# Attention scores in half of the array: 54 or 55 contracted rows, heads on alternating 64-row halves

## The chip, the cores and the metric

One Trainium2 chip, one core. The metric is device time of the whole program in microseconds (us), lower is better. TensorE is the matmul engine, VectorE, ScalarE and GpSimd are the other compute engines, SyncE only issues transfers here. SBUF is the on-chip memory with 128 partitions, PSUM the accumulator memory in which matmul results land.

## What is computed

Two transformer layers on x of shape (4, 512, 288), 16 heads of 18 columns each. Layer 0 normalises q and k per head and ends in a dense MLP; layer 1 has no head normalisation and ends in a mixture of four experts. The attention of either layer, cut to what matters:

```python
qkv = (modulate(ln(x)) @ w_qkv + b_qkv).reshape(B, N, 3, 16, 18).transpose(2, 0, 3, 1, 4)
q, k, v = qkv                               # layer 0: q = ln(q) * g_q, k = ln(k) * g_k
attn = softmax(einsum('bhqd,bhkd->bhqk', q, k) * 18 ** -0.5)
o = einsum('bhqk,bhkd->bhqd', attn, v)      # then @ w_proj + b_proj, gate, residual, MLP
```

## The kernel before

The kernel runs setup, attention 0, MLP 0, attention 1, MLP 1 one after the other. Attention walks over the 4 batches; a batch has 4 groups of heads (`g`), a group 4 heads (`j`), and the 512 tokens are 4 tiles of 128 (`i`). So a group has 16 score steps `n = 4 i + j`. The first three batches also prepare the next one ("prepares"): its transposes, its q, k and v, and the stacks described below. Batches are called first, loop (two of them) and last.

Scores need more precision than one reduced-precision matmul gives, so q and k are each split in a high and a low part, and a stack `STK{g}` holds, for each head, three blocks of 18 rows: (q high, k high), (q low, k high), (q high, k low). One matmul over these 54 rows gives the score. Row 54 (`M_ROW`) holds the negated row maximum on the q side and 1.0 on the k side, so the same matmul subtracts the maximum. A stack has `KS_ROWS` = 96 rows; rows 55 to 95 are zero, and every score matmul contracts all 96.

Each score is made twice. `max_scores` (L488) writes scores with q stationary for the group *ahead* into `ps_max`, a ring of three PSUM banks; VectorE takes the row maximum (`maxima`, L841). `exp_scores` (L498) writes transposed scores of the present group into `ps_ring`, a ring of two banks; ScalarE takes the exponential (L674) into `probs`. TensorE's program is in order: for each `i`, the four steps exp, max, exp, max, then `values` of tile `i-1` (L513: the weights V are 19 columns wide, and the four heads of a group go to four 32-partition strips of `ps_out`), then two more exp and max pairs, then a filler, if the slot has one: transposes for x, q, k or the output (L437), `qkv` (L469), `project` (L482). At the end of a group `max_rows` (L506) transposes the 16 columns of maxima, ScalarE copies them to `neg_max_rows` (L648), and SyncE's queue moves them to row `M_ROW` (`max_row`, L1112, semaphore `m_loaded`). TensorE starts the next group only then.

The stacks are filled by SyncE too. q and k of a group are transposed to 72 rows (18 by 4 heads), ScalarE writes the high parts into `src` (L640, `qk_hi`), VectorE the low parts (L836, `qk_lo`), and `stacks` (L1105) issues six transfers of 72 rows of 2 KB. `src` exists once: `qk_hi` of a group waits until the stack before it has landed. SyncE's queue is in order. In a preparing batch it issues: stack 3 of this batch (its q and k are transposed after `i` = 2 of group 0), the maxima of group 1, those of group 2, stack 0 of the next batch, maxima, stack 1 (transposed after `i` = 1 of group 3), maxima, stack 2. After each `max_row` the row `M_ROW` of the used stack is set back to zero by a small transfer (L1126), since `max_scores` contracts it as well. The stacks are cleared by GpSimd (`clear_stacks`, L292 and L293) at the start.

Of the kernel before, what the change touches and what calls it, by code (L numbers as in the profile page):

```python
# [28 lines left out]
KS_ROWS = 96  # L29
M_ROW = 3 * HD  # L30

# [254 lines left out]
def clear_stacks(pool, S, rows_zero):  # L286


    pool.memset(f(S["zero_row"][:, :]), 0.0).then_inc(rows_zero, 1)
    pool.wait_ge(rows_zero, 1)  # L290
    for g in range(NG):
        pool.memset(f(S[f"STK{g}"][:, 0, :, :]), 0.0)  # L292
        pool.memset(f(S[f"STK{g}"][:, 1, :, :]), 1.0).then_inc(rows_zero, 1)  # L293


def attention(nc, sem, sb, pb, L, S):
# [11 lines left out]
    with ctx:  # L308
# [25 lines left out]
        QKN = t("QKN", [P, TB, 2 * NG, HD, HG])  # L334
# [4 lines left out]
        zero_row = S["zero_row"]  # L339

# [68 lines left out]
        FIRST_LOADS = 16 * 2 * len(PARTS)  # L409
        LOADS = 16 * (2 * len(PARTS) + 1)  # L410
# [14 lines left out]
        def _(pe):  # L425
# [25 lines left out]
            def qk_transposes(where, g):  # L451
                for s_, name in enumerate("qk"):
                    transposes(f"{name}{g}", where, GC,
                               lambda i: QKN[:, i, NG * s_ + g, :, :].rearrange("p d j -> p (d j)"))

# [30 lines left out]
            def max_scores(g, j, i):  # L486

                pe.matmul(ps_max[:, (i * HG + j) % MAX_RING, :], STK[g][:, 0, j, P * i:P * i + P],  # L488
                          STK[g][:, 1, j, :], start=True, stop=True).then_inc(max_full, 1)

            def exp_scores(b, g, n):

                i, j = divmod(n, HG)
                if n >= RING:
                    pe.wait_ge(ring_done, events(b, g) + (n - RING + 1))
                elif n == 0:
                    pe.wait_ge(ring_done, events(b, g))
                pe.matmul(ps_ring[:, n % RING, :], STK[g][:, 1, j, P * i:P * i + P],  # L498
                          STK[g][:, 0, j, :], start=True, stop=True).then_inc(ring_full, 1)
# [9 lines left out]
            def values(b, g, i):  # L509

                for j in range(HG):
                    pe.wait_ge(ring_done, events(b, g) + (HG * i + j + 1))
# [4 lines left out]
            def batch(section, b):  # L517
                where, nb = (section, b), b + 1
                prepares, projects = section != "last", section != "first"
                for g in range(NG):  # L520
                    ahead = (g + 1) % NG
                    has_ahead = g < NG - 1 or prepares
                    pe.wait_ge(m_loaded, b * (16 * NG) + (16 * g + 16))
                    for i in range(TB):
                        for j in range(HG):
                            n = HG * i + j
                            exp_scores(b, g, n)
                            if has_ahead:
                                if n == 0:
                                    pe.wait_ge(loaded[ahead],  # L530
                                               (nb if ahead == 0 else b) * LOADS + FIRST_LOADS)
# [3 lines left out]
                                max_scores(ahead, j, i)  # L535
# [44 lines left out]
            for i in range(TB):  # L580
                for j in range(HG):
                    if i * HG + j >= MAX_RING:
                        pe.wait_ge(max_done, i * HG + j - MAX_RING + 1)
                    max_scores(0, j, i)
# [12 lines left out]
        def _(act):  # L597
# [25 lines left out]
            def squares(nb, i):  # L623
                if head_norm:
# [3 lines left out]
                    act.activation(qk_sq[:, :].rearrange("p (g j d) -> p g d j", j=HG, d=HD),  # L628
# [14 lines left out]
            def max_rows(event, n_groups):  # L643

                if not isinstance(n_groups, int) or n_groups >= 1:
                    act.wait_ge(m_loaded, n_groups * 16)
# [15 lines left out]
            def batch(section, b):  # L662
# [4 lines left out]
                for g in range(NG):  # L667
                    for i in range(TB):
                        if i >= 2:
                            act.wait_ge(pv_done, b * (NG * TB) + (TB * g + i - 1))  # L670
                        for j in range(HG):
                            n = HG * i + j
# [50 lines left out]
        def _(dve):  # L723
# [52 lines left out]
            def qkv(where, nb, i):  # L776
# [4 lines left out]
                dst = (qk[:, i % 2, :].rearrange("p (g j d) -> p g j d", j=HG, d=HD) if head_norm  # L781
                       else QKN[:, i, :, :, :].rearrange("p g d j -> p g j d"))
                cut = HALF // GC
# [3 lines left out]
                heads = lambda ap: ap.rearrange("p (g j d) -> p g j d", j=HG, d=HD)  # L787
# [4 lines left out]
                dve.tensor_tensor(dst[:, cut:2 * NG], heads(ps_shared[:, kb, 0:rest]),  # L792
# [29 lines left out]
            def head_gain(nb, i):  # L822

                dve.wait_ge(cen_scaled, nb * TB + (i + 1))
                for s_ in range(2):
                    half = QKN[:, i, NG * s_:NG * s_ + NG, :, :]
                    gn = dve.tensor_tensor(half, half,  # L827
                                           S["gain"][:, s_, :].unsqueeze(1).unsqueeze(3)
                                           .to_broadcast([P, NG, HD, HG]), ALU.mult)
# [9 lines left out]
            def maxima(n, done):  # L839
                dve.wait_ge(max_full, done + (n + 1))  # L840
                dve.reduce_max(neg_max[:, (n % HG) * TB + n // HG:(n % HG) * TB + n // HG + 1],  # L841
# [140 lines left out]
        def _(pool):  # L982
# [20 lines left out]
            def centre(where, nb, i):  # L1003
# [3 lines left out]
                    qk[:, i % 2, :].rearrange("p (g j d) -> p g j d", j=HG, d=HD),  # L1007
                    h_mean[:, i, :].rearrange("p (g j) -> p g j", j=HG).unsqueeze(3)
                    .to_broadcast([P, 2 * NG, HG, HD]),
                    ALU.subtract).then_inc(cen_done, 1)  # L1010

            def scale_heads(where, nb, i):

                n = nb * TB + (i + 1)
                if where[0] != "before":
# [11 lines left out]
                    h_rstd[:, :].rearrange("p (g j) -> p g j", j=HG).unsqueeze(3)  # L1027
                    .to_broadcast([P, 2 * NG, HG, HD]),
# [67 lines left out]
        def _(sp):  # L1096
            def stacks(where, g):
# [5 lines left out]
                for at, parts in enumerate(PARTS):  # L1103
                    for s_, part in enumerate(parts):
                        sp.dma_start(f(STK[g][HD * at:HD * at + HD, s_, :, :]), f(src[:, part, :])  # L1105
                                     ).then_inc(loaded[g], 16)

            def max_row(g, n):
# [3 lines left out]
                sp.dma_start(f(STK[g][M_ROW:M_ROW + 1, 0, :, :]), f(neg_max_rows[:, :])  # L1112
                             ).then_inc(m_loaded, 16)

            def batch(section, b):
# [3 lines left out]
                for g in range(NG):  # L1119
# [19 lines left out]
            if l > 0:  # L1139
                sp.wait_ge(rows_zero, 2)  # L1140
            stacks(("before", None), 0)
            if l > 0:
                sp.wait_ge(rows_zero, 1 + NG)
# [532 lines left out]
def build(nc, A, out):  # L1676
    outer = ExitStack()
    with outer:
# [48 lines left out]
        def attention_stacks(ctx, l):  # L1727
            S["zero_row"] = sb(ctx, f"zero_row{l}", [NH, P], F32R)
            for g in range(NG):
                S[f"STK{g}"] = sb(ctx, f"STK{g}_{l}", [KS_ROWS, 2, HG, NB], F32R)  # L1730
# [43 lines left out]
```

## Time and profile before

| | |
|---|---|
| median of 3 runs | 1640.86 us (1633.59 to 1643.44) |
| profiled execution, first to last instruction | 1636.6 us; no other time of this execution is given, and the span lies between the lowest and the highest of the three runs |
| mean granted TensorE clock | 0.896 of full speed |
| TensorE matmul busy | 1345.1 us, 82% |
| TensorE weight load busy | 977.6 us, 60% (overlaps the matmuls) |
| VectorE, ScalarE, GpSimd busy | 974.7, 611.9, 320.4 us |
| transfers | 60.74 MB |

Busy time of a matmul counts its way through the pipeline, so back-to-back matmuls overlap in it; the distance from start to start is what one costs in a stream. PE is TensorE, PEld its weight loads, DVE VectorE, ACT ScalarE, POOL GpSimd, SPq SyncE's queue. In a row, "96\*128" is contracted rows by weight columns, "x8" the number of merged instructions, and the bracket the idle time of the engine before them and what ended it. A matmul of fp32 operands appears as two.

### The profile page before, as it was taken

How to read it: one execution, taken by the hardware profiler on the slowest of the kernel's cores; microseconds unless marked ns; L12 is line 12 of the kernel's file. 1: busy time of each engine (PE TensorE's matmuls, PEld its weight loads, DVE VectorE, ACT ScalarE, POOL GpSimd, SP SyncE). 2: the span in 40 equal slices, each digit the busy share in tenths (PEclk: the TensorE clock that was granted, in tenths of full speed). 3: DMA queues.
4: the chain of work that ended last, by engine and by line, in shares of the span. 5: the costliest groups of instructions: out<-in, count | busy, mean ns of one | idle time of the engine just before them, and what ended most of it. 6: DMA issues, size and time to landing. Idle time of an engine off the chain costs nothing. (4 is left out here: it accounts for less than half of the span.)

```text
span 1636.6 us, 20800 instructions
## 1 busy us (share of the span) xinstructions
PE 1345.1 (82%) x7033; PEld 977.6 (60%) x7033; DVE 974.7 (60%) x1882; ACT 611.9 (37%) x1046; POOL 320.4 (20%) x200
## 2 busy tenths in 40 slices
PE   6468788888784998488898888859986998799998
PEld 1335454454443898355464544358885897789887
DVE  2757667576546655476666665465577446644545
ACT  1225455555554331244645455544321222122221
POOL 3405326254011310500001010110155002200000
PEclk9659889899896999779899998969987999899999
DMA  6031120211204000231213122030022000000000
GB/s 218 27 66 23 30 60 9 58 22 40 49 2 126 1 1 1 65 66 23 44 23 67 22 44 44 1 102 1 1 73 65 8 0 26 18 0 0 15 14 29
DMA packets 36258, 60.74 MB, mean 37 GB/s; under 512 B 4611, under 2 KB 19060, under 8 KB 36190
## 3 DMA queue, kind: packets, MB, share of 16 engines
q1 hardware_dynamic: 36190, 59.87, 14.2%
q8 instruction: 38, 0.62, 0.2%
q14 instruction: 30, 0.25, 0.1%
HBM read 28.67 MB, written 2.41 MB: 19 GB/s over the span
## 5 line engine op out<-in xcount | busy, mean ns | idle before, releaser
L841 DVE TENSOR_REDUCE neg_max_a<-ps_max 128x1 f32<-128x512 f32 x512 | 324.6, 682 | 112.9 <-PE ps_max L488 111.5
L674 ACT ACTIVATE probs_a<-ps_ring 128x512 f32<-128x512 f32 x512 | 282.5, 595 | 236.3 <-PE ps_ring L498 230.9
L1638 PE MATMUL ps_y<-W_m,HHI_m 128*128 128x288 f32 x1440 | 299.3, 301 | 38.7 <-DVE HLO_m L1530 38.5
L1622 PE MATMUL ps_h<-XS_m,W_m 128*128 (+3 forms) x1260 | 321.5, 400 | 4.9 <-DVE W_m L1458 4.9
L1390 ACT ACTIVATE G_m<-ps_h,b1T 128x512 f32<-128x512 f32 x180 | 123.2, 688 | 464.6 <-PE ps_h L1622 462.7
L498 PE MATMUL ps_ring<-STK 96*128 96x512 f32 x512 | 247.3, 486 | 55.7 <-DMA STK<-neg_max_rows_a 37.7
L1638 PEld LDWEIGHTS ps_y<-W_m,HHI_m 128*128 128x128 f32 x1440 | 242.3, 193 | 58.0 <-DVE HLO_m L1530 45.8
L1622 PEld LDWEIGHTS ps_h<-XS_m,W_m 128*128 128x128 f32 (+1 forms) x1260 | 233.8, 192 | 48.5 <-issue 5.3
L488 PE MATMUL ps_max<-STK 96*128 96x512 f32 x512 | 231.0, 462 | 0.2
L498 PEld LDWEIGHTS ps_ring<-STK 96*128 96x128 f32 x512 | 106.1, 208 | 202.2 <-ACT probs_a L674 128.0
L1528 DVE CAST HHI_m<-G_m 128x512 fp32r<-128x512 f32 x180 | 89.2, 495 | 230.5 <-ACT G_m L1390 230.3
L1638 PE MATMUL ps_y<-W_m,HLO_m 128*128 128x288 f32 x720 | 215.4, 299 | 0.0
L513 PE MATMUL ps_out<-probs_a,V_a 128*19 128x512 f32 x1024 | 142.2, 621 | 0.0
L1530 DVE TENSOR_TENSOR HLO_m<-G_m,HHI_m 128x512 fp32r<-128x512 f32 x180 | 137.4, 763 | 6.2
L1638 PEld LDWEIGHTS ps_y<-W_m,HLO_m 128*128 128x128 f32 x720 | 138.4, 192 | 0.0
L488 PEld LDWEIGHTS ps_max<-STK 96*128 96x128 f32 x512 | 112.3, 220 | 26.6 <-DVE neg_max_a L841 14.2
L469 PE MATMUL ps_shared<-Wqkv,XS_a 128*128 128x432 f32 (+1 forms) x448 | 100.4, 378 | 10.2 <-DVE XS_a L773 6.5
L469 PEld LDWEIGHTS ps_shared<-Wqkv,XS_a 128*128 128x128 f32 (+1 forms) x448 | 88.9, 201 | 23.6 <-ACT XS_a L621 7.4
L836 DVE TENSOR_TENSOR src_a<-ps_shared,src_a 72x512 fp32r<-72x512 f32 x64 | 41.3, 682 | 61.6 <-ACT src_a L640 61.3
L437 PE MATMUL ps_shared<-ident,QKN_a 128*72 128x128 f32 x256 | 38.2, 297 | 47.2 <-DVE QKN_a L827 24.8
L1048 POOL TENSOR_TENSOR xn_a<-xn_a,gates 128x1152 f32<-128x1152 f32 x6 | 15.8, 2636 | 268.8 <-DVE xn_a L871 268.8
L1021 POOL TENSOR_TENSOR h_rstd_a<-h_v_a,neg_half 128x32 f32<-128x32 f32 x12 | 65.4, 5453 | 1.0
(172 smaller groups left out, 1188.7 us busy)
## 6 DMA issues: line engine op xcount, KB each, us to landing
STK<-src_a SPq DMA_DIRECT2D x192, 144.0 KB
raw_m<-in_L_cond_w SPq DMA_DIRECT2D x18, 576.0 KB, 3.9
X<-in_x SPq DMA_DIRECT2D x1, 2304.0 KB, 15.4
gates<-mod_rows SPq DMA_DIRECT2D x4, 576.0 KB, 5.3
out<-X SPq DMA_DIRECT2D x4, 576.0 KB, 3.0
raw_m<-in_L_cond_w SPq DMA_DIRECT2D x14, 144.0 KB, 2.6
wm_s<-in_L_cond_w_mod SPq DMA_DIRECT2D x1, 1728.0 KB
wm_s<-in_L_cond_w_adaln SPq DMA_DIRECT2D x1, 1728.0 KB
```

Of the source, the lines that this page charges most:

```text
L469: mm = pe.matmul(ps[:, 0:HALF], XS[0:r, x, P * i:P * i + P], Wqkv[0:r, w, HALF * h:HALF * h + HALF], start=(n == 0), stop=(n == len(PAIRS) ...
L488: pe.matmul(ps_max[:, (i * HG + j) % MAX_RING, :], STK[g][:, 0, j, P * i:P * i + P], STK[g][:, 1, j, :], start=True, stop=True).then_inc(m ...
L498: pe.matmul(ps_ring[:, n % RING, :], STK[g][:, 1, j, P * i:P * i + P], STK[g][:, 0, j, :], start=True, stop=True).then_inc(ring_full, 1)
L513: mm = pe.matmul(ps_out[32 * j:32 * j + HD + 1, :], V[:, i, HG * g + j, :], probs[:, i % 2, j, :], start=(i == 0), stop=(i == TB - 1))
L674: act.activation(probs[:, i % 2, j, :], ps_ring[:, n % RING, :], ACT.Exp, scale=SCALE).then_inc(ring_done, 1)
L841: dve.reduce_max(neg_max[:, (n % HG) * TB + n // HG:(n % HG) * TB + n // HG + 1], ps_max[:, n % MAX_RING, :], AX, negate=True).then_inc(ma ...
L1021: pool.tensor_tensor(h_rstd[:, :], h_v[:, :], S["neg_half"][:, :], ALU.pow).then_inc(h_rstd_done, 1)
L1390: act.activation(G[:, c % 3, :], ps_h[:, c % 3, :], ACT.Gelu_apprx_tanh, bias=S["b1T"][l][:, NHC * e + c:NHC * e + c + 1]).then_inc(gelu_d ...
L1528: dve.tensor_copy(HHI[:, c % 3, :], G[:, c % 3, :]).then_inc(h_hi, 1)
L1530: dve.tensor_tensor(HLO[:, c % 3, :], G[:, c % 3, :], f(HHI[:, c % 3, :]), ALU.subtract).then_inc(h_lo, 1)
L1622: mm = pe.matmul(ps_h[:, c % 3, :], W1[e % n_slots][0:r, w, P * c:P * c + P], XS[0:r, x, bass.ds(b * NB, NB)], start=(m == 0), stop=(m == ...
L1638: mm = pe.matmul(ps_y[:, k, 0:C], h[:, c % 3, cols], w2[:, w, c, :], start=(c == 0 and m == 0), stop=(c == NHC - 1 and m == 2))
```

## The change

The stack becomes a tensor of all 128 partitions, with two heads per half: heads 0 and 1 of a group in rows 0 to 54, heads 2 and 3 in rows 64 to 118. A score matmul now contracts only 54 rows (max) or 55 rows (exp) of one half. The order of heads and of exp and max is such that successive score matmuls alternate between the halves. Each of the six transfers of a stack becomes two of 36 rows, and the transfer of the maxima becomes two. Since `max_scores` no longer reads `M_ROW`, the transfers that zero it are gone, and so are the clears of the q side. TensorE waits for the stack of the group ahead before its first exp instead of after it. The layout of `QKN` has two heads innermost instead of four.

```diff
             def max_scores(g, n):
+                i, at = divmod(n, HG)
+                half, jj = divmod(MAX_HEADS[at], PER_HALF)
+                rows = slice(64 * half, 64 * half + M_ROW)
+                pe.matmul(ps_max[:, n % MAX_RING, :], STK[g][rows, 0, jj, P * i:P * i + P],
+                          STK[g][rows, 1, jj, :], start=True, stop=True).then_inc(max_full, 1)
             def exp_scores(b, g, n):
-                i, j = divmod(n, HG)
+                i, at = divmod(n, HG)
+                half, jj = divmod(EXP_HEADS[at], PER_HALF)
+                rows = slice(64 * half, 64 * half + M_ROW + 1)
...
+        EXP_HEADS, MAX_HEADS = (0, 2, 1, 3), (2, 0, 3, 1)
...
-                            exp_scores(b, g, n)
+                            if n == 0 and has_ahead:
+                                pe.wait_ge(loaded[ahead],
+                                           (nb if ahead == 0 else b) * LOADS + FIRST_LOADS)
+                            if j % 2 == 0:
+                                exp_scores(b, g, n)
                             if has_ahead:
...
-                                max_scores(ahead, j, i)
+                                max_scores(ahead, n)
+                            if j % 2:
+                                exp_scores(b, g, n)
...
-                        sp.dma_start(f(STK[g][HD * at:HD * at + HD, s_, :, :]), f(src[:, part, :])
-                                     ).then_inc(loaded[g], 16)
+                        for half in range(HALVES):
+                            row = 64 * half + HD * at
+                            sp.dma_start(f(STK[g][row:row + HD, s_, :, :]),
+                                         f(src[36 * half:36 * half + 36, part, :])
+                                         ).then_inc(loaded[g], 16)
...
-                sp.dma_start(f(STK[g][M_ROW:M_ROW + 1, 0, :, :]), f(neg_max_rows[:, :])
-                             ).then_inc(m_loaded, 16)
+                for half in range(HALVES):
+                    row = 64 * half + M_ROW
+                    sp.dma_start(f(STK[g][row:row + 1, 0, :, :]),
+                                 f(neg_max_rows[8 * half:8 * half + 8, :])).then_inc(m_loaded, 16)
...
-                    if prepares:
-                        sp.dma_start(f(STK[g][M_ROW:M_ROW + 1, 0, :, :]), f(zero_row[:, :])
-                                     ).then_inc(loaded[g], 16)
...
-                S[f"STK{g}"] = sb(ctx, f"STK{g}_{l}", [KS_ROWS, 2, HG, NB], F32R)
+                S[f"STK{g}"] = sb(ctx, f"STK{g}_{l}", [P, 2, PER_HALF, NB], F32R)
```

With `EXP_HEADS` and `MAX_HEADS` the order of four steps is exp head 0 (lower half), max 2 (upper), max 0 (lower), exp 2 (upper), exp 1 (lower), max 3 (upper), max 1 (lower), exp 3 (upper).

## Rows read from the trace of the kernel before

**Rows 1.** Windows of the trace by stage: both attentions, then the last MLP.
```profile
113.00:500.00 387.00, 317.86 (x1555) 184.62 (x1555) 247.64 (x434) 202.32 (x363) 127.30 (x63) 0.91 0.15 33
710.50:1056.00 345.50, 299.46 (x1505) 174.23 (x1507) 217.27 (x365) 186.07 (x348) 26.90 (x15) 0.93 0.17 37
...
1056.00:1637.00 581.00, 511.71 (x2948) 456.78 (x2944) 325.34 (x658) 139.66 (x204) 80.39 (x48) 0.93 0.08 25
```

**Rows 2.** The page's costliest groups: the row maxima and the exponentials.
```profile
L841 DVE TENSOR_REDUCE neg_max_a<-ps_max 128x1 f32<-128x512 f32 x512 | 324.6, 682 | 112.9 <-PE ps_max L488 111.5
L674 ACT ACTIVATE probs_a<-ps_ring 128x512 f32<-128x512 f32 x512 | 282.5, 595 | 236.3 <-PE ps_ring L498 230.9
```

**Rows 3.** Timeline, all engines, one period without filler (start, duration in us).
```profile
461.86 0.50 PE L498 MATMUL ps_ring<-STK 96*128 96x512 f32 x1
...
462.20 0.40 PE L488 MATMUL ps_max<-STK 96*128 96x512 f32 x1
...
462.40 1.09 ACT L674 ACTIVATE probs_a<-ps_ring 128x512 f32<-128x512 f32 x2 [1.05 <-PE ps_ring L498]
462.44 0.40 PE L498 MATMUL ps_ring<-STK 96*128 96x512 f32 x1
...
462.64 2.48 DVE L841 TENSOR_REDUCE neg_max_a<-ps_max 128x1 f32<-128x512 f32 x4 [0.64 <-PE ps_max L488]
...
463.05 0.51 PE L498 MATMUL ps_ring<-STK 96*128 96x512 f32 x1
...
463.63 0.41 PE L498 MATMUL ps_ring<-STK 96*128 96x512 f32 x1
...
464.19 1.05 PE L513 MATMUL ps_out<-probs_a,V_a 128*19 128x512 f32 x8
...
465.18 0.50 PE L498 MATMUL ps_ring<-STK 96*128 96x512 f32 x1
```

**Rows 4.** Timeline: two score matmuls at the lower of the two clocks.
```profile
192.22 0.63 PE L488 MATMUL ps_max<-STK 96*128 96x512 f32 x1
...
192.64 0.63 PE L498 MATMUL ps_ring<-STK 96*128 96x512 f32 x1
```

**Rows 5.** Timeline: a block of four score matmuls between a filler and the values.
```profile
876.38 1.04 PE L437 MATMUL ps_shared<-ident,QKN_a 128*72 128x128 f32 x8
877.17 0.47 PE L498 MATMUL ps_ring<-STK 96*128 96x512 f32 x1
...
878.25 1.05 PE L513 MATMUL ps_out<-probs_a,V_a 128*19 128x512 f32 x8
```

**Rows 6.** Windows of one loop batch, exp matmuls alone (PE, PEld, clock, DMA).
```profile
800.80:814.10 13.30, 6.45 (x12) 2.86 (x12) 0.79 0.30 67
814.10:826.90 12.80, 1.77 (x4) 0.75 (x4) 1.00 0.33 72
826.90:851.50 24.60, 6.96 (x16) 3.00 (x16) 1.00 0.01 1
```

**Rows 7.** Timeline of SyncE's queue: stacks, then maxima.
```profile
402.38 5.01 SPq L1105 DMA_DIRECT2D STK<-src_a  x6
408.79 0.57 SPq L1112 DMA_DIRECT2D STK<-neg_max_rows_a  x1
...
426.30 4.89 SPq L1105 DMA_DIRECT2D STK<-src_a  x6
431.32 0.56 SPq L1112 DMA_DIRECT2D STK<-neg_max_rows_a  x1
```

**Rows 8.** Timeline: TensorE's first exp matmul after that transfer of maxima.
```profile
436.07 0.77 PE L498 MATMUL ps_ring<-STK 96*128 96x512 f32 x1 [6.16 <-DMA STK<-neg_max_rows_a]
```

**Rows 9.** The transfers of maxima: who waited (us, times), and issue to landing.
```profile
PE ps_ring L498: 37.7, 17
DMA to landing us min/median/max: 1.8/3.3/4.7
```

**Rows 10.** Window while a stack is moved (clock, busy share of 16 DMA engines, GB/s).
```profile
405.00:406.00 1.00, 1.00 (x10) 0.15 (x9) 0.87 (x2) 0.43 (x1) 0.00 (x0) 1.00 0.55 152
```

More of the change, by code:

```diff
@@ L333, in attention @@
         h_rstd = t("h_rstd", [P, 2 * NH])
-        QKN = t("QKN", [P, TB, 2 * NG, HD, HG])
+        QKN = t("QKN", [P, TB, 2 * NG * HALVES, HD, PER_HALF])
         v_in = t("v_in", [P, TB, C])
@@ L497, in exp_scores @@
                     pe.wait_ge(ring_done, events(b, g))
-                pe.matmul(ps_ring[:, n % RING, :], STK[g][:, 1, j, P * i:P * i + P],
-                          STK[g][:, 0, j, :], start=True, stop=True).then_inc(ring_full, 1)
+                pe.matmul(ps_ring[:, n % RING, :], STK[g][rows, 1, jj, P * i:P * i + P],
+                          STK[g][rows, 0, jj, :], start=True, stop=True).then_inc(ring_full, 1)
             def max_rows(n_groups, before):
@@ L509, in values @@
             def values(b, g, i):
-                for j in range(HG):
-                    pe.wait_ge(ring_done, events(b, g) + (HG * i + j + 1))
+                for at, j in enumerate(EXP_HEADS):
+                    pe.wait_ge(ring_done, events(b, g) + (HG * i + at + 1))
                     mm = pe.matmul(ps_out[32 * j:32 * j + HD + 1, :], V[:, i, HG * g + j, :],
@@ L579, in _ @@
             pe.wait_ge(loaded[0], FIRST_LOADS)
[L580 to L584, printed above, removed]
+            for n in range(SCORES):
+                if n >= MAX_RING:
+                    pe.wait_ge(max_done, n - MAX_RING + 1)
+                max_scores(0, n)
             max_rows(1, None)
@@ L670, in batch @@
                             act.wait_ge(pv_done, b * (NG * TB) + (TB * g + i - 1))
-                        for j in range(HG):
-                            n = HG * i + j
+                        for at, j in enumerate(EXP_HEADS):
+                            n = HG * i + at
                             act.wait_ge(ring_full, events(b, g) + (n + 1))
@@ L791, in qkv @@
                 rest = QKW - HALF
-                dve.tensor_tensor(dst[:, cut:2 * NG], heads(ps_shared[:, kb, 0:rest]),
+                dve.tensor_tensor(dst[:, cut:2 * NG * HALVES], heads(ps_shared[:, kb, 0:rest]),
                                   heads(bias[:, HALF:QKW]), ALU.add).then_inc(qk_done if head_norm else qkn_done, 1)
@@ L825, in head_gain @@
                 for s_ in range(2):
-                    half = QKN[:, i, NG * s_:NG * s_ + NG, :, :]
+                    half = QKN[:, i, NG * HALVES * s_:NG * HALVES * (s_ + 1), :, :]
                     gn = dve.tensor_tensor(half, half,
                                            S["gain"][:, s_, :].unsqueeze(1).unsqueeze(3)
-                                           .to_broadcast([P, NG, HD, HG]), ALU.mult)
+                                           .to_broadcast([P, NG * HALVES, HD, PER_HALF]), ALU.mult)
                 gn.then_inc(qkn_done, 1)
```

51 lines of the change are left out of this document (22 added, 29 removed).

## Prediction

> **What bounds the kernel now.** I first cut the trace into stages. The change touches only the two attentions, 387 and 346 us; the last MLP alone has 581 us that stay as they are [rows 1]. In both attentions matmuls are busy for 82 to 87% of the time, VectorE for about 63%, ScalarE for about 53%: no engine is full, so the next view is the timeline, to see what hands over to what. Three regimes show.
>
> One: the plain period, which has no filler. It takes 465.18 - 461.86 = 3.32 us. A score matmul costs 0.24 us from start to start (462.20 to 462.44), 0.34 behind the values. The third exp matmul starts only at 463.05: its bank is free when the first exponential is over. Two exponentials take 1.09 us, so one takes 0.54; the four maxima take 2.48 of the 3.32 us. Both engines idle for about 1 us a period, since TensorE puts its eight score matmuls and then the values (0.99 us) in line [rows 3]. The row maxima and exponentials wait for TensorE for most of their idle time over the whole run too [rows 2].
>
> Two: where a filler stands beside the scores. There the rings have drained, and four score matmuls cost 1.08 us from filler to values [rows 5]: TensorE is the bound.
>
> Three: stretches in which SyncE's queue is the bound. A stack is issued in 4.9 to 5.0 us, six times 0.83, and while it moves, 0.55 of 16 DMA engines are busy, as if nine were full: the data, not the issue, sets the pace. The maxima stand behind it: stack issued from 426.30, maxima issued at 431.32 [rows 7, 10], and TensorE, idle for 6.16 us, starts the group at 436.07 [rows 8]. That is 9.8 us from the first issue, whatever TensorE does in the meantime. This pattern comes three times in each of the six preparing batches and once in each last batch, 20 times; 17 such waits of the matmuls sum to 37.7 us [rows 9]. In a loop batch of 90 us of layer 1 the first 13.3 us (12 exp matmuls) are free of this pattern, the next 12.8 us (4) are under it, and the 24.6 us of group 1 (16) are free again [rows 6]; groups 2 and 3 have eight free ones each by the same timeline, so 44 of 64 are free.
>
> **The change, part by part.** *Two halves at once.* The gain rests on an exp and a max matmul running together. The trace has no two row halves; the nearest row is the values matmuls, which use column strips: eight instructions in the 0.99 us until the next work starts, 0.12 apiece [rows 3]. So strips do run together. A weight load of a wide matmul must still go ahead of each: eight transposes with their loads fit in 0.79 us (876.38 to 877.17), about 0.10 each [rows 5]. I take 0.26 us for a pair against 0.46 to 0.48, a gain of 0.20; bounds 0 (no overlap) and 0.24 (complete).
> The Trainium skill (TensorE: Matmul & The Clock Gate, Part 3, measured speedup) gives 3.07 times for four row tiles; by its efficiency of 77% two tiles would make a pair 0.31 us and the gain 0.17. No run here shows it yet.
>
> How much of that arrives depends on the regime. At filler blocks all of it: 22 pairs of a loop batch lie there (6 in group 0, 12 in group 1, 2 each in groups 2 and 3), 22 x 0.20 = 4.4 us. At the lower clock (1.2 of 2.4 GHz) a matmul costs 0.42 us [rows 4], a pair 0.85, and would cost what an exponential costs then, 0.60: 0.25 for about 6 pairs, 1.5 us. At a group's start the two banks and the exponential set the rhythm; only the tail shrinks. There, and in the plain period, the third exp still comes at 1.19 us (463.05), the fourth at about 1.73, when the second exponential is over (2 x 0.54 + 0.54 + 0.1), and since its max partner now goes before it, the values follow 0.31 later, at 2.04 instead of 2.33 [rows 3]: 0.29 per period, with three group starts 0.9 us. Sum 6.8 us a batch, 41 for six. In the last batches about ten periods are free, mostly plain: 4 us each, 8 for two. Gross gain 49 us. VectorE's four maxima (2.48 us) fit into 3.03.
>
> *Switches.* Fillers and scores both used the whole array height; now each filler has a switch before and after. The nearest rows are scores to values and back: 0.32 us instead of 0.24 going in, 0.34 instead of 0.24 coming out [rows 3], so 0.1 each, bounds 0 and 0.2. About 8 fillers per preparing batch lie in free stretches: 16 x 0.1 x 6 = 10 us, with the last batches 11; bounds 0 and 22.
> The Trainium skill (TensorEngine Tiling (Array Packing), Key Properties) says that changing the tiling mode drains the engine, which speaks against this change. The rows agree that a change costs something; taking the drain as what a wide matmul's 0.40 us of duration exceeds its pitch of 0.24, 0.16 each, would make this term 18 us.
>
> *Transfers.* A stack is now 12 issues of half the rows, with the same bytes. An issue of 72 pieces takes 0.83 from start to start, one of 16 takes 0.56 [rows 7]; between them 36 pieces give about 0.64, with the gap 0.70. Twelve take 8.4 us, which is longer than the 6.8 us or so of data behind them, so the issue becomes the pace. Then come two transfers of maxima, the second starting near 9.1, landing 1.8 us later at the least [rows 9]: 10.9 against 9.8 us, +1.1. Twenty places: 22 us. The lower bound is 0.3 each (data still the pace, one more small transfer), the upper one no cheaper issue at all: 12 x 0.83 = 10.0, then 0.7 and 1.8, 12.5 us, +2.7. Where no stack stands ahead (after group 1), the extra 0.6 us falls under the projection's matmuls. The zeroing transfer stood behind the maxima, nothing waited for it: nothing won. `qk_hi` waits for the stack before it, so the output transposes at the end of group 3 shift by the same 1.1 us, in parallel with the maxima and counted with them. At each attention's start the first stack and the first maxima are exposed: 2 x (1.1 + 0.6), 3 us.
>
> *Clock.* TensorE gains idle time in the queue-bound stretches and fills less in the free ones, so some group starts will fall to the lower clock that were at the upper (in the 24.6 us of group 1 the granted clock was 1.00 [rows 6]). With paired matmuls a start at the lower clock costs about 0.5 us more; I put 6 us for a dozen, bounds 0 and 15.
>
> *The rest.* Waiting for the next stack before the first exp costs nothing: that stack was issued at least a group earlier. Shorter clears on GpSimd and the other innermost stride of `QKN` lie beside other work; bounds -4 and +2, taken as 0.
>
> Sum against the profiled span: 49 gained; 11 + 22 + 3 + 6 = 42 lost; net -7, 1636.6 to about 1630. From the median of the runs, 4 us above the span, the forecast is 1634 us, the same within what can be measured: about 1% is what a measurement of this kernel can tell from no change.
>
> **The rivals.** *Overlap wins (chance 0.25).* Switches and clock cost nothing and the DMA engines still set the pace of a stack: 49 - 6 - 1 = 42 gained, 1599 us. For it: strips overlap well in the values, and the DMA engines are the pace today. Against: issues double.
>
> *The queue decides (0.20), slower.* If an issue costs 0.83 us however few pieces it has, each of 20 starts loses 2.7, 54 us, the two beginnings 7: 49 - 54 - 7 - 11 - 6 = -29, 1670 us. It decides from about 0.73 us an issue on: there each of the 20 places loses 1.4 us and the beginnings 4 together, all that the gain leaves after switches and clock. For it: the six issues of a stack differ by nothing from one another, which looks like a fixed price. Against: smaller transfers in the same queue are issued in 0.56.
>
> *The halves don't overlap (0.18), slower.* Then a pair keeps 0.46 to 0.48 us, only the costs stay: 11 + 22 + 3 = 36, 1677 us. This is the case in which the change does not do what it says. For it: no row shows two wide matmuls together. Against: the column strips.
>
> **How the numbers follow.** The forecast has 0.37, with a range of its own of 1618 to 1650 (gain per pair 0.17 to 0.24, transfer +0.7 to +1.5). Eight in ten asks for most of the others: 1598 to 1674. Faster by over 1% (below 1624): the first rival and a tenth of the forecast's cases, 0.35. Slower by over 1% (above 1657): most of the last two rivals, 0.33. Within: 0.32.
>
> **What would show it.** Pairs: exp and max starting within 0.1 us of each other, pair to pair 0.25 us at filler blocks; plain period 3.0 instead of 3.32. Switches: filler to scores 0.1 us longer. Transfers: 12 issues in 8.4 us; first issue to the group's first exp 10.9 instead of 9.8; waits on maxima up from 37.7 us. Clock: mean of the attentions a little below 0.91 and 0.93. The prediction is wrong if pairs start 0.24 apart, if an issue stays at 0.83, or if the clock falls inside groups where only half the rows are used.

## The result, and the profile after

The change made the kernel slower. Its median is 1703.2 us (1699.1 to 1706.0, four runs), the kernel before ran in 1639.1 beside it (1633.6 to 1643.4), and the ratio is 1.040 (95% interval 1.038 to 1.043). The forecast was 1634 us with a range to 1674, so the time lies 29 us above the upper end. The profiled executions span 1636.6 and 1703.4 us, and the mean granted clock of TensorE fell from 0.896 to 0.849 (1.0 is the upper level, 2.4 GHz, and 0.5 the lower, 1.2 GHz).

The first view cuts the span of the kernel after into the two attentions and the last MLP, as [rows 1] do for before. The columns are length, busy time of PE, PEld, DVE, ACT and POOL with instructions, granted clock, share of 16 DMA engines, GB/s.

```profile
111.00:533.00 422.00, 314.54 (x1551) 157.20 (x1552) 243.76 (x433) 201.57 (x363) 123.09 (x63) 0.78 0.08 30
747.00:1122.00 375.00, 287.56 (x1510) 142.91 (x1511) 212.36 (x365) 184.98 (x346) 26.71 (x15) 0.84 0.09 34
1122.00:1703.40 581.40, 512.17 (x2945) 457.08 (x2940) 325.67 (x658) 139.12 (x202) 80.44 (x48) 0.93 0.08 25
```

The attentions are 35 and 30 us longer, with the clock at 0.78 and 0.84, and the MLP is as long as it was. The DMA engines move about the same bytes in 0.08 and 0.09 of their time, where it was 0.15 and 0.17 [rows 1]. A finer cut is by groups: I define a group as the time from its first exp matmul to the next group's first one, read from the timeline (the last group of an attention ends with its last values). The table sums the eight groups of each number (two layers, four batches):

| us | group 0 | group 1 | group 2 | group 3 | all 32 |
|---|---|---|---|---|---|
| before | 209.2 | 196.4 | 165.8 | 150.1 | 721.5 |
| after | 225.0 | 206.8 | 176.7 | 177.0 | 785.5 |

Of the 66.8 us between the spans 64.0 lie inside the groups; the first group starts 1.9 us earlier, and the two MLPs with what lies around them are 3.5 and 1.2 us longer. Group 3 carries most, 26.9 us, and group 1, which I had called free of the queue, is 10.4 us longer and not shorter.

*Did the halves work together?* The timeline after: first the scores around a filler, which answer to [rows 5], then one plain period, which answers to [rows 3].

```profile
446.15 0.50 PE L500 MATMUL ps_ring<-STK 55*128 55x512 f32 x1
...
446.50 0.40 PE L500 MATMUL ps_ring<-STK 55*128 55x512 f32 x1
446.82 1.07 PE L433 MATMUL ps_shared<-ident,QKN_a 128*72 128x128 f32 x8
447.82 0.49 PE L500 MATMUL ps_ring<-STK 55*128 55x512 f32 x1
...
448.49 1.05 PE L515 MATMUL ps_out<-probs_a,V_a 128*19 128x512 f32 x8
...
493.89 0.50 PE L500 MATMUL ps_ring<-STK 55*128 55x512 f32 x1
...
493.90 0.73 PE L488 MATMUL ps_max<-STK 54*128 54x512 f32 x2
...
494.23 0.40 PE L500 MATMUL ps_ring<-STK 55*128 55x512 f32 x1
...
495.08 0.49 PE L500 MATMUL ps_ring<-STK 55*128 55x512 f32 x1 [0.45 <-ACT probs_a L678]
...
496.00 1.05 PE L515 MATMUL ps_out<-probs_a,V_a 128*19 128x512 f32 x8
...
496.98 0.50 PE L500 MATMUL ps_ring<-STK 55*128 55x512 f32 x1
```

They did. The exp and the max matmul start within 0.01 us of each other, the next pair follows 0.34 us later, where two in a row cost 0.48 before, and the period is 3.09 us instead of 3.32. The filler of eight transposes, however, holds its place for 1.00 us instead of 0.79 [rows 5], with nothing changed in it. From the filler to the values pass 1.67 us, before 1.87.

*What did the queue do?* SyncE's timeline of the kernel after answers to [rows 7].

```profile
1004.10 9.64 SPq L1113 DMA_DIRECT2D STK<-src_a  x12
1013.93 1.36 SPq L1123 DMA_DIRECT2D STK<-neg_max_rows_a  x2
```

The view of the stacks as tiles gives the duration of each kind of issue (ns, smallest/median/largest, first and last start). Before, then after:

```profile
L1105 SPq DMA_DIRECT2D STK<-src_a x192: 778/779/1002, 86.5 to 1001.1; - x192
```
```profile
L1113 SPq DMA_DIRECT2D STK<-src_a x384: 751/761/1357, 82.2 to 1063.6; - x192
L1123 SPq DMA_DIRECT2D STK<-neg_max_rows_a x64: 626/647/682, 108.4 to 1103.5; - x64
```

Twelve half-size issues take 9.64 us, 0.80 each, twice the 4.9 to 5.0 us of the six big ones. The group behind this stack starts here (TensorE, timeline):

```profile
1016.64 0.50 PE L500 MATMUL ps_ring<-STK 55*128 55x512 f32 x1 [3.53 <-DMA STK<-neg_max_rows_a]
1016.64 0.73 PE L488 MATMUL ps_max<-STK 54*128 54x512 f32 x2
```

From the first issue to the first exp pass 12.5 us; before it was 9.8 [rows 7, 8]. In the view of waits (total us, times, longest) two lines of TensorE grew. Before, then after:

```profile
PE ps_shared L437 <- DVE src_a L836: 40.2, 10, 10.4
```
```profile
PE ps_ring L500 <- DMA STK<-neg_max_rows_a: 70.0, 18, 8.7
PE ps_shared L433 <- DVE src_a L840: 58.2, 10, 12.3
```

The waits for the maxima grew from 37.7 [rows 9] by 32.3 us, and those of the output transposes, which wait for a bank that `qk_lo` frees, by 18.0: the single `src` is held until its stack has landed, so a slow stack delays the next high and low parts, and with them the bank.

*What did the clock do?* The last group of the last batch has no transfers and no maxima: exponentials, values, and the same work in both kernels. Before, then after, windows of layer 1's:

```profile
1044.50:1057.00 12.50, 10.95 (x50) 3.45 (x49) 1.03 (x3) 8.68 (x16) 5.28 (x2) 1.00 0.00 1
```
```profile
1089.80:1105.80 16.00, 13.29 (x84) 6.19 (x83) 11.39 (x21) 9.56 (x18) 0.00 (x0) 1.00 0.00 1
1105.80:1122.00 16.20, 13.96 (x48) 3.80 (x48) 0.86 (x3) 8.69 (x16) 5.26 (x2) 0.62 0.01 1
```

The group ahead of it ran at 1.00; in this one TensorE fell to the lower level, and the group took 17.5 us instead of 13.1. The same in layer 0 makes it 8.8 us for both. The free group 1 shows the clock too; here is after's of a loop batch, which answers to the third of [rows 6]: 0.88 where there was 1.00.

```profile
871.20:897.30 26.10, 23.49 (x129) 14.47 (x129) 16.01 (x29) 11.81 (x22) 0.00 (x0) 0.88 0.00 1
```

### The profile page after: what moved, and what is told of

The parts are those of the page before. It is cut to its first block and busy times, and to the rows that moved or that the text cites. A ratio compares the mean times of both kernels' runs of the same rounds, so it can differ in the third digit from the quotient of the medians.

```text
span 1703.4 us, 21002 instructions
## 1 busy us (share of the span) xinstructions
PE 1327.6 (78%) x7033; PEld 918.8 (54%) x7033; DVE 964.8 (57%) x1882; ACT 610.3 (36%) x1046; POOL 293.8 (17%) x190
## 5 line engine op out<-in xcount | busy, mean ns | idle before, releaser
L500 PE MATMUL ps_ring<-STK 55*128 55x512 f32 x512 | 254.4, 570 | 113.9 <-DMA STK<-neg_max_rows_a 70.0
L500 PEld LDWEIGHTS ps_ring<-STK 55*128 55x128 f32 x512 | 103.8, 229 | 289.9 <-ACT probs_a L678 141.8
L488 PE MATMUL ps_max<-STK 54*128 54x512 f32 x512 | 245.4, 566 | 8.8 <-DVE neg_max_a L847 7.7
L515 PE MATMUL ps_out<-probs_a,V_a 128*19 128x512 f32 x1024 | 167.8, 726 | 0.0
L488 PEld LDWEIGHTS ps_max<-STK 54*128 54x128 f32 x512 | 100.7, 234 | 31.4 <-DVE neg_max_a L847 29.8
L466 PE MATMUL ps_shared<-Wqkv,XS_a 128*128 128x432 f32 (+1 forms) x448 | 109.7, 403 | 9.1 <-DVE XS_a L777 6.5
L466 PEld LDWEIGHTS ps_shared<-Wqkv,XS_a 128*128 128x128 f32 (+1 forms) x448 | 93.8, 215 | 28.0 <-issue 11.5
```

Source lines behind the costliest of these rows:

```text
L466: mm = pe.matmul(ps[:, 0:HALF], XS[0:r, x, P * i:P * i + P], Wqkv[0:r, w, HALF * h:HALF * h + HALF], start=(n == 0), stop=(n == len(PAIRS) ...
L488: pe.matmul(ps_max[:, n % MAX_RING, :], STK[g][rows, 0, jj, P * i:P * i + P], STK[g][rows, 1, jj, :], start=True, stop=True).then_inc(max_ ...
L500: pe.matmul(ps_ring[:, n % RING, :], STK[g][rows, 1, jj, P * i:P * i + P], STK[g][rows, 0, jj, :], start=True, stop=True).then_inc(ring_fu ...
L515: mm = pe.matmul(ps_out[32 * j:32 * j + HD + 1, :], V[:, i, HG * g + j, :], probs[:, i % 2, j, :], start=(i == 0), stop=(i == TB - 1))
```

## The experiments

The change has three parts that can be priced alone: twice as many transfers, fewer contracted rows, and the overlap. No kernel below leaves out any of the computation.

**1. The transfers alone.** The kernel before, with each stack in twelve transfers of 36 source rows and the maxima in two.

```diff
-                        sp.dma_start(f(STK[g][HD * at:HD * at + HD, s_, :, :]), f(src[:, part, :])
-                                     ).then_inc(loaded[g], 16)
+                        for half in range(2):
+                            sp.dma_start(f(STK[g][HD * at + 9 * half:HD * at + 9 * half + 9, s_, :, :]),
+                                         f(src[36 * half:36 * half + 36, part, :])
+                                         ).then_inc(loaded[g], 16)
...
```

> The kernel before, with only its transfers split as in the change: each stack in 12 transfers of 36 rows (9 stack rows each) and the maxima in two; 96 rows contracted as before. Theory A (an issue costs SyncE nearly the same whatever its size, so the queue is the bound at 20 group starts): an issue every 0.81 us, about 12.7 us from the first issue of a stack to the first exp matmul instead of 9.8, so 2.5 to 3 us at 20 starts, 45 to 65 us slower. Rival B (the falling clock makes most of the loss, transfers little): under 25 us slower.

Measured: 1724.1 us, ratio 1.053 (1.050 to 1.056), 86 us slower. Its issues (ns) and then its waits (us, times, longest):

```profile
L1106 SPq DMA_DIRECT2D STK<-src_a x384: 751/761/1305, 87.1 to 1089.2; - x192
```
```profile
PE ps_ring L498 <- DMA STK<-neg_max_rows_a: 78.6, 18, 9.5
PE ps_shared L437 <- DVE src_a L836: 63.8, 10, 13.5
```

So an issue of half the pieces costs nearly the same, and the split alone costs more than the whole change, and more than the 45 to 65 us that I had expected. The two waits grew by 40.9 and 23.6 us, 64.5 together; the clock went from 0.896 to 0.876. The last groups, which have no transfers, stay at 13.1 us.

The 86 us are not quite the price of the change's own transfers. Here each of the twelve writes nine rows of a stack, there eighteen rows of a half. In attention 1 (window 761.1 to 1131.0) the DMA engines are busy for 0.14 of the time, as against 0.09 in the change, and from the first issue to the group's first exp pass 13.1 us (415.90 to 429.02), as against 12.5.

**2. The rows alone.** The kernel before, contracting 54 and 55 rows, or rows 0 to 63, or a stack of 128 rows.

```diff
-                pe.matmul(ps_ring[:, n % RING, :], STK[g][:, 1, j, P * i:P * i + P],
-                          STK[g][:, 0, j, :], start=True, stop=True).then_inc(ring_full, 1)
+                pe.matmul(ps_ring[:, n % RING, :], STK[g][0:M_ROW + 1, 1, j, P * i:P * i + P],
+                          STK[g][0:M_ROW + 1, 0, j, :], start=True, stop=True).then_inc(ring_full, 1)
...
```

> The kernel before, with only the contracted rows changed: exp matmuls read rows 0 to 54, max matmuls rows 0 to 53 of the same stacks, all heads in the same rows, nothing alternates, transfers as before. Theory A (the granted clock falls because fewer rows are at work in each matmul): granted clock of the attentions down from 0.91 and 0.93 to about 0.85, the last group of the last batch takes about 17.5 instead of 13.1 us, 15 to 35 us slower in all. Rival B (the clock falls because paired matmuls and longer queue waits leave TensorE idle): within 3 us of before, clock unchanged.

> The kernel before with rows 0 to 63 contracted in every score matmul (rows 55 to 63 zero). If the clock follows groups of 32 rows at work, 64 rows are the same as 54 or 55: about 1774 us. If it follows the rows themselves, nine of the 41 missing rows come back: about 1735 to 1760 us. If it followed only rows that hold data: 1774 us as well, but then the 128 rows could not have gained.

> The kernel before with stacks of 128 rows instead of 96, the additional rows zero: every score matmul contracts 128 rows. If the number of rows at work keeps the clock up: granted clock of the attentions slightly above 0.91 and 0.93 and 3 to 15 us faster. If rows beyond 96, or rows of zeros, count for nothing: within 3 us of before.

| contracted rows | median us | ratio (interval) | mean clock |
|---|---|---|---|
| 54 and 55 | 1773.6 | 1.083 (1.078 to 1.089) | 0.789 |
| 64 | 1739.7 | 1.062 (1.056 to 1.067) | 0.818 |
| 96 (before) | 1637.6 | 1 | 0.896 |
| 128 | 1624.8 | 0.993 (0.990 to 0.996) | 0.912 |

Rows of zeros make this kernel faster. They are zero on the q side only: rows 55 and up hold 1.0 on the k side (`clear_stacks`), so what I called zero rows above are products with zero. For 55 rows I had expected 15 to 35 us, and it is 136: the direction was right, the size was not. The first group of layer 0 shows how: windows of before, and of the kernel with 55 rows.

```profile
112.90:140.20 27.30, 23.97 (x113) 15.59 (x114) 19.04 (x33) 15.89 (x27) 3.91 (x4) 0.86 0.31 66
```
```profile
113.60:149.60 36.00, 35.59 (x113) 20.29 (x114) 18.17 (x28) 16.52 (x27) 3.72 (x3) 0.56 0.23 50
```

The same matmuls fill 35.59 of 36.00 us: TensorE is busy all the time, at its lower level for most of it (0.56), and is the bound. Since it is that slow, the queue is hidden behind it, and its waits on the maxima fall from 37.7 to 7.7 us. Whether this follows from the rows by themselves or from where the falls happen to come isn't shown; the order of the four sizes is.

Not all of it is clock. With up to 64 rows the fillers cost more in the undivided stack too, where neither the halves nor the layout of `QKN` has changed. Here is one with 55 rows, at the upper level:

```profile
329.62 0.39 PE L488 MATMUL ps_max<-STK 54*128 54x512 f32 x1
329.94 1.07 PE L437 MATMUL ps_shared<-ident,QKN_a 128*72 128x128 f32 x8
330.94 0.50 PE L498 MATMUL ps_ring<-STK 55*128 55x512 f32 x1
```

It is entered after 0.32 us and left after 1.00; before, 0.23 (856.82 to 857.05 in its timeline) and 0.79 [rows 5]. That is 0.3 us a filler, and scores follow a filler 80 times in the whole run, so about 24 us by this estimate. The 34 us between 55 and 64 rows and the 13 between 96 and 128 have no such part.

**3. The order alone.** The kernel before with exp, max, max, exp.

```diff
-                            exp_scores(b, g, n)
+                            if j % 2 == 0:
+                                exp_scores(b, g, n)
...
+                            if j % 2:
+                                exp_scores(b, g, n)
```

> The kernel before with only the order of the four score steps changed to exp, max, max, exp (96 rows, no halves). Theory A (the change's shorter plain period comes from overlap, the order alone brings little while matmuls run one after another): within 5 us of before. Rival B (the order alone shortens the plain period by letting the values follow the last exp): plain period near 3.1 us, 5 to 15 us faster.

Measured: 1639.6 us, ratio 1.001 (0.999 to 1.003). The order costs nothing and brings nothing.

**4. The change without its overlap.** Heads in the order 0, 1, 2, 3 for both, so that partners lie in the same half.

```diff
-        EXP_HEADS, MAX_HEADS = (0, 2, 1, 3), (2, 0, 3, 1)
+        EXP_HEADS, MAX_HEADS = (0, 1, 2, 3), (0, 1, 2, 3)
```

> The changed kernel with only the order of heads altered: exp and max both take heads 0, 1, 2, 3, so an exp and the max beside it use the same half and cannot run together; transfers, rows (54 and 55) and layout as in the change. Theory A (the overlap of halves is worth far more than the 49 us forecast, because at a low clock every score matmul is dear): clock down further, 1800 to 1850 us, 100 to 150 above the change. Rival B (overlap worth about what was forecast): 1735 to 1765 us.

Measured: 1806.0 us, ratio 1.103 (1.099 to 1.108), clock 0.780. The alternation alone is thus worth 103 us to the change. The parts don't add: 86 for the split and 136 for the rows would be 222, and together they cost 168, because each hides some of the other's waits (22.7 us on the maxima here). One detail counts against rows as the only ruler of the clock: the last groups have 55 rows here too, one matmul after the other, and both stay at 1.00 and take 13.1 us. Layer 0's:

```profile
564.50:577.00 12.50, 10.94 (x48) 3.40 (x48) 0.86 (x3) 8.69 (x16) 5.27 (x2) 1.00 0.01 1
```

**5. The change with a second queue.** The upper half's transfers of each stack are issued by GpSimd, with semaphores of their own.

```diff
-                        for half in range(HALVES):
-                            row = 64 * half + HD * at
-                            sp.dma_start(f(STK[g][row:row + HD, s_, :, :]),
-                                         f(src[36 * half:36 * half + 36, part, :])
-                                         ).then_inc(loaded[g], 16)
+                        sp.dma_start(f(STK[g][HD * at:HD * at + HD, s_, :, :]),
+                                     f(src[0:36, part, :])).then_inc(loaded[g], 16)
...
+                        row = 64 + HD * at
+                        pool.dma_start(f(STK[g][row:row + HD, s_, :, :]),
+                                       f(src[36:72, part, :])).then_inc(loaded_up[g], 16)
...
```

> The changed kernel, with the transfers of the upper half of every stack issued by GpSimd's queue and those of the lower half by SyncE's, six each, with semaphores of their own; the maxima in two transfers as in the change. If the price of issues in one queue is what made the change slower: SyncE issues a stack in 4.8 us again, waits on the maxima near the 37.7 us of before, 1610 to 1650 us. Rival (GpSimd's issues are slower, or what counts is the number of transfers, not the queue): 1680 us or more.

Measured: 1597.0 us, ratio 0.974 (0.971 to 0.978): 106 us below the change and 41 below the kernel before. Its issues, its waits, and the window of group 1 of a loop batch:

```profile
L1137 SPq DMA_DIRECT2D STK<-src_a x192: 752/758/967, 86.0 to 961.1; - x192
L1076 POOL DMA_DIRECT2D STK<-src_a x192: 590/590/815, 86.6 to 960.6; - x192
```
```profile
PE ps_ring L501 <- DMA STK<-neg_max_rows_a: 18.8, 11, 4.1
PE ps_shared L434 <- DVE src_a L846: 26.5, 10, 8.1
```
```profile
802.30:826.10 23.80, 21.03 (x130) 12.54 (x129) 16.49 (x31) 11.82 (x22) 0.00 (x0) 1.00 0.00 1
```

Both waits are now below those of before, and the free group 1 (the last line) is back at 1.00 and takes 23.8 us instead of 24.6 [rows 6]. The 32 groups sum to 686.5 us, so the queue is what turned the gain into a loss. The clock is not back everywhere: its mean is 0.871, and the eight groups 1 together still take 202.8 us, 6.4 more than before. Is the second queue a gain of its own? In the kernel before, with 128 rows, the k side went to GpSimd:

> A version meant to beat both: the kernel before with 128 contracted rows (73 of them zero) and the three q-side transfers of each stack on SyncE's queue, the three k-side ones on GpSimd's. If the 20 queue-bound group starts shrink: the wait for maxima falls by more than half and the time to 1585 to 1610 us. Rival (the same DMA engines carry both queues, or GpSimd issues slowly): 1620 us or more.

Measured: 1631.1 us, ratio 0.996 (0.994 to 0.998), no better than 128 rows alone. The waits on the maxima stayed at 41.0 us, and the maxima now took 5.3 us to land (median), before 3.3 [rows 9]. So with transfers of 72 rows the data was the pace and another issuer changes nothing; with 36 rows the issue is, as the windows of DMA share say: before 0.55 [rows 10], after, while a stack is being issued, 0.22 to 0.27.

```profile
403.00:404.00 1.00, 0.25 (x2) 0.00 (x0) 1.00 (x2) 0.95 (x2) 0.00 (x0) 0.90 0.27 96
405.00:406.00 1.00, 1.00 (x11) 0.50 (x4) 0.00 (x0) 0.36 (x1) 0.00 (x0) 1.00 0.22 74
```

That half of the engines idle has a reason in the Trainium skill (DMA: Bandwidth & Descriptors, Why a DMA increments its semaphore by 16 and not by 1): a transfer is spread over the largest number of engines, at most 16, that divides the outer sizes of both sides. 72 or 36 rows to 18 rows give nine of 16, 0.56, and the 0.55 agrees; longer windows of the kernel before, such as 1000.98 to 1004.98, read up to 0.62, so the trace bears the nine out only roughly.

Two queues bring more than the lost issue time back. The last stack of layer 1 takes 7.7 us from its first issue to the group's first exp (957.12 to 964.82), where the kernel before and the 128-row kernel with two queues take 9.8. The bytes are the same in all three. Why they land sooner here isn't settled, but it is part of the 41 us.

**6. Zero rows in the changed kernel.** `M_ROW` becomes 63, so that each half contracts 63 and 64 rows, nine of them zero on the q side; then the same with two queues.

```diff
-M_ROW = 3 * HD
+M_ROW = 63
...
+        pool.memset(f(S[f"STK{g}"][:, 0, :, :]), 0.0)
```

> The changed kernel with 63 rows contracted for the maxima and 64 for the exponentials in each half (rows 54 to 62 are zero on the q side again); halves, order and all 384 pieces of stacks stay as changed. Theory C (the granted clock follows the number of rows at work in a matmul, zeros included): the granted mean rises from 0.85 by 0.02 to 0.03 and the time falls by 15 to 35 us, to 1670 to 1688. Rival D (the clock is low because score matmuls now stand two at a time and leave the array with less of other work, or for the longer waits at group starts): no change, 1695 to 1710, with the clock at 0.85.

> The changed kernel with the upper half's stack transfers issued from GpSimd's queue and with 63 and 64 rows contracted per half. Theory C: both gains stand side by side, 15 to 30 us below the 1597 of the kernel with two queues alone, 1567 to 1582, clock near 0.89. Rival D: the same as with two queues alone, 1590 to 1603, clock 0.87.

Measured: 1699.9 us, ratio 1.036 (1.034 to 1.038), and 1590.2 us, ratio 0.970 (0.966 to 0.974). Theory C fell: nine more rows were worth 34 us in the undivided stack and bring 3 and 7 us here, with intervals that overlap those without them. The clock moves from 0.849 to 0.856 and from 0.871 to 0.891. Why nine rows matter in the one kernel and hardly in the other isn't shown.

**7. Work added to hold the clock.** The change with 128-row matmuls into `ps_max` that nobody reads: ten before each group's wait for its maxima, four per token tile in the last group.

```diff
+            def keep_busy(g, n):
+                for k in range(n):
+                    pe.matmul(ps_max[:, k % MAX_RING, :], STK[g][:, 1, 0, 0:P], STK[g][:, 1, 0, :],
+                              start=True, stop=True)
...
+                    keep_busy(g, 10)
                     pe.wait_ge(m_loaded, b * (32 * NG) + (32 * g + 32))
...
+                            elif j % 2:
+                                keep_busy(g, 2)
```

> The changed kernel with 128-row matmuls added whose result nobody reads: ten ahead of each group's wait for its maxima, and four per token tile in the last group of the last batch, which otherwise has exponentials alone. Theory E (the granted clock falls where the array is little used and comes back when it is, and part of the loss is groups that start at the lower clock): the last groups take 13.5 to 14.5 us instead of 17.5 and 17.6, the preparing groups that start cold lose 0.5 to 1.5 us each, in all 15 to 40 us faster than the change, 1663 to 1688. Rival F (the queue's wait is the whole loss, the clock costs nothing at the starts): the last two groups alone or nothing, 1694 to 1705, or up to 20 us slower where the added matmuls outlast the wait (ten cost 4 us at the lower clock).

Measured: 1724.2 us, ratio 1.053 (1.050 to 1.056), 21 us slower than the change. By groups: the eight groups 0 are 1.3 to 3.5 us shorter, 18.0 in all, so their start at the lower clock did cost about that much. The last groups fall to 15.9 us, not 13.5 to 14.5: the clock is at 1.00, but TensorE is now full.

```profile
1124.20:1140.00 15.80, 15.80 (x65) 5.69 (x64) 0.00 (x0) 9.12 (x16) 3.47 (x2) 1.00 0.00 0
```

Groups with little to wait for paid instead: the preparing groups 1 grew by up to 3.8 us and the preparing groups 3 by 3.1 to 4.7. Theory E was right on the mechanism and wrong on the balance. So the last kernel has six such matmuls ahead of group 0 only, beside the four per token tile of the last groups, on top of two queues and 64 rows:

```diff
+                    if g == 0:
+                        keep_busy(g, 6)
```

> The kernel with two queues and 63 and 64 rows (1590 us), with six unread 128-row matmuls ahead of the wait for maxima of each batch's group 0 only, and four per token tile in the last group. In the changed kernel ten of them made group 0 1.3 to 3.5 us shorter, and made groups longer where there was little to wait for, so only group 0 has them here. Theory E: 1 to 2 us less in each of eight groups 0 and 1.5 us in each last group, 1574 to 1584. Rival F: the wait here is short (20.9 us in all), so six matmuls only delay: 1590 to 1602.

Measured: 1583.0 us (1581.9 to 1584.1), ratio 0.967 (0.965 to 0.968), clock 0.909, the fastest of all: 55 us below the kernel before. Against the 1590.2 us without the added matmuls it is 7 us less; the intervals of the two ratios overlap a little, but by groups the gain is where it was expected: the eight groups 0 are 9.5 us shorter and the two last groups 1.5 us each, and preparing groups 3 give part of it back. Group 0 of a loop batch of layer 1 runs at 1.00 from end to end.

```profile
766.20:788.00 21.80, 19.18 (x116) 10.96 (x115) 15.84 (x26) 13.00 (x24) 8.68 (x13) 1.00 0.25 82
```

## Why the prediction was wrong

*The failed step is the transfers*, in its sentence "between them 36 pieces give about 0.64, with the gap 0.70". I drew a line between an issue of 72 pieces (0.83) and one of 16 (0.56). Measured are 0.80 from start to start for 36: in this range the price hardly follows the pieces. The rival "the queue decides" had named this case and its sign. It put the price at +2.7 us a place, and that is what a place shows (12.5 against 9.8). Its 61 us for places and beginnings are still less than the 86 of the split alone, in which a place takes 13.1 us. A part left out is the second chain. I had said that the output transposes shift "in parallel with the maxima and counted with them"; they are 18 us of waits of their own in the change, 24 in the split. And longer waits cost clock, for which both sums had only 6 us.

*The second failed step is the clock*, 6 us with a bound of 15. I thought only of a few more starts at the lower level. The last two groups alone lost 8.8 us, and the eight groups 0 got 18.0 back when TensorE was kept at work. Some of those 18 were lost in the kernel before too, so the term is above 9 and not pinned down further. Worse, I priced the removal of 41 rows at nothing. Without overlap it costs 136 us, of which the fillers explain some 24. I had written that the prediction fails "if the clock falls inside groups where only half the rows are used", and gave that no chance and no price.

*The gross gain* was put at 49 us. Where TensorE is the bound the block of two pairs went from 1.08 [rows 5] to 0.67 us, 0.20 a pair, the number forecast, but by luck: a pair takes 0.34 us and not 0.26, so the value from the transposes' loads was too low, and the old block had cost 0.54 a pair with its way in and out, not 0.46 to 0.48. In a plain period the gain was 0.23 instead of 0.29. The 0.31 us that I had worked out as an estimate from the 3.07 times of the Trainium skill (TensorE: Matmul & The Clock Gate, Part 3, measured speedup) came nearer than 0.26; the measured pair is 0.34. With the queue relieved the gain shows: the kernel with two queues is 41 us below before, though part of that is the shorter wait, which the old layout did not get from two queues. The alternation alone is worth 103 us, in kernels whose clock is 0.849 with it and 0.780 without; that it saves most at the lower level is my reading and not shown by itself, and 49 was no estimate of it.

*The switches* held in their sum and not in their parts: 0.2 us a filler, all that shows of it on one side. From the filler to the scores 0.21 was added (0.79 [rows 5] to 1.00); from the last pair to the filler pass 0.32 us, no more than from pair to pair, though where 54 or 55 rows come one matmul at a time the way into the filler costs 0.09 more (0.32 against 0.23, experiment 2); and values to scores stay at 0.98 (0.99 in [rows 3]). The Trainium skill's sentence that changing the tiling mode drains the engine (TensorEngine Tiling (Array Packing), Key Properties) is borne out going into the halves, by 0.21 us, and going out of them where no pair covers it, by 0.09; between values and scores nothing shows. My 0.16 for each switch, from which I had worked out 18 us, makes 0.32 a filler, and 0.21 was added.

*What held*: the two halves run together, so the third rival is out, though the overlap is not complete in the prediction's own sense (0.34 us a pair, not 0.24); the plain period (3.09 for 3.03); the order and the earlier wait for the stack costing nothing (the order by its own run, the wait by no row that grew); the start of each attention small. VectorE's maxima were said to fit, and in a plain period they do; over the run TensorE's matmuls now wait 21 times for them, 7.7 us in all, where the kernel before had no such wait, and its weight loads wait 29.8 us for them instead of 14.2.

One of the chances does not follow from its own terms: the first rival's 0.25 and a tenth of the forecast's 0.37 make 0.29 for "faster by over 1%", not 0.35.

The forecast sum had 49 gained and 42 lost. The losses that can be named are 50 us of new waits of TensorE (32.3 and 18.0), 9 of the last groups, and 11 of switches (0.2 a filler by the timeline, at the count of the prediction), 70 together, which with a gain of 49 would be 21 us slower; the change is 64 slower. The other 43 are gain that did not come, and a clock lower inside the groups is the part of it that rows show: group 1, which has no transfers ahead of it, is 10.4 us longer, at a clock of 0.88 instead of 1.00 in the loop batch above, and at 1.00 it is 0.8 us shorter (23.8 against 24.6). How the rest divides isn't settled.

## What to carry to other kernels

Price a transfer by its issue as well as by its bytes, and count every one that goes through the same queue: a transfer can be split for nothing only if the data is still the pace afterwards. Here six issues of 0.83 us hid behind the data, and twelve of 0.80 did not. A queue-bound wait can be paid twice, by the wait and by the clock at which TensorE comes back from it: keeping it at work gave the eight groups 0 back 18 us. And look at the granted clock of a changed stretch before calling saved array rows a saving: zero rows may be what keeps a narrow matmul at full clock.

## What the runs showed that I had not expected

- Contracting 128 rows of which 73 are zero on the q side is faster than contracting 55 (1624.8 against 1773.6 us in the undivided stack).
- Issuing a transfer within SBUF takes 0.76 us on SyncE's queue for 36 pieces and 0.78 for 72, and on GpSimd's 0.59 for 36 and, in the 128-row kernel with two queues, 0.58 for 72.
- Groups at either level come from nearly the same instructions: the exp-only group takes 13.1 us with 55 rows in same-half order, 16.9 and 17.2 with all heads in rows 0 to 54, and 17.5 in alternating order. With 64 rows it takes 13.1 us in the undivided stack and still 17.5 and 17.6 in alternating halves. So it is not the number of rows alone; what decides no run here shows.
- Eighty more matmuls that nobody reads (48 ahead of groups 0, 32 in the last groups) made the kernel 7 us faster (1590.2 to 1583.0; all five runs with them lie below the fastest of the four without, 1585.5).
